# Sparse attention layer: output weights folded into the values, 128 queries a tile, band and mask added on VectorE

## The chip, the cores and the metric

One core of a Trainium2 chip runs the whole program, one launch. The time is that of the device in microseconds, the median of the runs; a profile of one more execution shows where it goes. TensorE's granted clock is given as a share of 2.4 GHz: 0.50 is 1.2 GHz.

## The reference

Four layers on an image tensor of 4 x 56 x 56 tokens with 128 channels: window attention, channel attention, sparse attention with an expert layer, self-attention with a recurrence. The change touches the sparse attention of the third:

```python
def _spike_indicators(x, Ws, bs):          # which positions ever fire
    cur_t = jnp.swapaxes(x @ Ws + bs, 0, 1)
    def step(mem, c):
        mem = decay * mem + c
        spk = mem >= THRESHOLD
        return jnp.where(spk, 0.0, mem), spk.astype(jnp.float32)
    ...
local = (j <= i) & (j >= i - 128)
mask = (local | (j % 64 == 0) | (j < 4)) & spike_bool[None, :]
Q, K, V = x @ Wq + bq, x @ Wk + bk, x @ Wv + bv
w = nan_to_num(softmax(where(mask, Q K^T * scale, -inf)))
out = (w @ V) @ Wo + bo                    # added to the residual
```

`x` is the layer-normed residual. All is float32. A query sees up to 129 keys before and at its place, and 52 global keys of its image (49 multiples of 64 and positions 1 to 3), where the column has fired.

## The kernel before

Tensors lie channels first: `resid` is [128, 12544]. `TILE` is 112 tokens, `CHUNK` four of them (448), 28 tiles and 7 chunks an image. A float32 matmul runs as two instructions, each with its own load of the stationary operand. Engines work through lists of steps; `pipelined(eng, count, ops)` gives each operation a lag, and an engine does in round s the operation of item s - lag, in the order written. All waits are counts on semaphores.

The sparse layer is `sparse_attention`, in three blocks with a barrier between each two.

1. **First stage.** `Norm` (mean by a matmul with `mean_w`, centre on VectorE, square and log/exp on ScalarE, variance by a matmul, multiply on VectorE) chunk by chunk. TensorE's `project` gives the current of each token, four matmuls per chunk with one column (L1074), `take_current` copies them (L1092). GpSimd keeps the normed chunk in `q_t` (L1063).
2. **Middle stage.** VectorE finds which positions fire by 24 rounds of a scan (L1263) and a gate (L1259). Beside it ScalarE stages a chunk of `q_t` in `normed` (L1324), TensorE makes q, k (L1346, L1349) and the values (L1353), ScalarE copies them out, GpSimd adds `bv` (L1183) and stores the values to DRAM, `v_dram` (L1188). The weights are loaded at the start of this stage. At the end come the check of the scan (`count`, L1359), the sum over images, and the mask through DRAM into `local_mask` and `every_mask`.
3. **The loop** over 112 tiles. TensorE: `scores` of 240 local and 52 global keys, with the band added by a bf16 identity product (L1445) and the masks by one-row products (L1446, L1450); `turn`, three transposes (L1457); `product` with the values (L1466); `project` with `wo` (L1473). ScalarE: `take_query` (L1486), `exponential` (L1492), `copy_mixed` (L1498). VectorE: `normalise` (L1516, L1519, L1521), `largest` (L1507, L1511), `copy_turned` (L1527), `add` to the residual (L1533). SP loads the values of a tile into one of two slots when the tile two before has left them, with three small loads more where an image begins.

VectorE's order and its lags in the loop:

```python
pipelined(dve, TILES, [(1, normalise), (0, largest), (2, copy_turned), (4, add)])
```

Other layers hold operations like the new ones: the window layer adds its bias on VectorE and takes the largest in one instruction (`tensor_tensor_reduce`, L642, then L649), and a bias to its values out of PSUM (L405); the channel layer scales 128x128 values by a per-row factor on VectorE (L965) while GpSimd adds to the residual (L1007).

## Time and profile before

| what | before |
|---|---|
| median of 3 runs | 3376.17 us (3374.24 to 3378.56) |
| the profiled execution, its own time | 3368.16 us |
| its span | 3366.5 us |
| mean granted clock | 0.945 |
| PE busy | 2995.6 us (89%) |
| DVE busy | 2365.0 us (70%) |
| ACT busy | 1808.8 us (54%) |
| POOL busy | 765.9 us (23%) |
| DMA | 246.49 MB, mean 73 GB/s |

PE is TensorE's matmuls, PEld its weight loads, DVE VectorE, ACT ScalarE, POOL GpSimd, SP the engine that issues most transfers. Times inside the profile are counted from the start of its span. L1443 is line 1443 of the kernel. In a row, `out<-in` names the tiles, `128x448` is partitions by elements, `x8` means eight instructions merged; brackets hold the idle time before an instruction and what ended it.

### The profile page before, as it was taken

The page shows a single profiled execution, that of the slowest core. Times are in us where ns is not written, and L with a number is a line of the kernel's source. Part 1 is how long each engine was busy: PE and PEld are TensorE (multiplying, and loading weights), DVE is VectorE, ACT ScalarE, POOL GpSimd, SP SyncE. Part 2 cuts the span into 40 slices and gives each one's busy share as a digit, 9 for nine tenths or more (in the row PEclk, how much of TensorE's full clock was granted, in tenths as well). Part 3 has the DMA queues.
Part 4 walks back from the last instruction along what each step waited for, and adds up shares of the span by engine and source line. Part 5 has one row for each costly group of instructions (what it writes and reads, how often), then busy time and mean ns, then how long its engine had stood idle before and what let it go on. Part 6 is the DMA issues. An engine that isn't in the chain of part 4 may idle for free. (4 is left out here: it accounts for less than half of the span.)

```text
span 3366.5 us, 67113 instructions
## 1 busy us (share of the span) xinstructions
PE 2995.6 (89%) x17112; PEld 2150.5 (64%) x17112; DVE 2365.0 (70%) x6973; ACT 1808.8 (54%) x4355; POOL 765.9 (23%) x837
## 2 busy tenths in 40 slices
PE   6799988799999998779999667759989989999887
PEld 4577765455555554547776344339878879888556
DVE  4599976687878783637776742658888888888653
ACT  2599972455555554553334611445555555555474
POOL 5488861133333322250000000210020020020100
PEclk9799999799999999899999889879999999999898
DMA  8522226110101000021111037472231231212101
GB/s 247 169 67 66 67 56 184 44 31 17 31 17 31 16 16 0 16 74 42 46 47 29 0 128 278 144 239 70 64 106 52 71 101 58 81 51 61 35 0 76
DMA packets 289823, 246.49 MB, mean 73 GB/s; under 512 B 57078, under 2 KB 264909, under 8 KB 287818
## 3 DMA queue, kind: packets, MB, share of 16 engines
q1 hardware_dynamic: 282922, 221.09, 21.9%
q0 software_dynamic: 6800, 24.22, 2.5%
q8 instruction: 43, 0.70, 0.1%
q14 instruction: 58, 0.48, 0.0%
HBM read 175.36 MB, written 80.17 MB: 76 GB/s over the span
## 5 line engine op out<-in xcount | busy, mean ns | idle before, releaser
L2289 ACT ACTIVATE self_whole<-self_score_ps,self_shift 128x448 f32<-128x448 f32 (+1 forms) x700 | 444.5, 635 | 409.2 <-PE self_score_ps L2211 386.5
L927 PE MATMUL chan_out_ps<-chan_probs,chan_scaled 128*128 128x448 f32 (+1 forms) x1400 | 644.7, 544 | 10.8 <-ACT chan_part L991 9.6
L2211 PE MATMUL self_score_ps<-self_query_t,self_key_t 128*128 128x448 f32 (+1 forms) x2100 | 552.4, 372 | 36.5 <-DMA self_key_t<-self_zt 36.0
L2230 PE MATMUL self_out_ps<-self_probs,self_key 128*128 128x448 f32 (+1 forms) x2100 | 547.8, 370 | 10.9 <-DVE self_probs L2332 10.8
L948 DVE TENSOR_SCALAR_CACHE_REDUCE chan_probs<-chan_score_ps 128x448 f32<-128x448 f32 (+1 forms) x700 | 426.9, 621 | 153.2 <-PE chan_score_ps L916 137.7
L916 PE MATMUL chan_score_ps<-chan_g_row,chan_f_cols 96*128 96x448 f32 (+1 forms) x700 | 493.1, 712 | 20.8 <-DMA chan_values<-hh_scratch 17.3
L2332 DVE TENSOR_TENSOR self_probs<-self_whole,self_probs 128x448 fp32r<-128x448 f32 (+1 forms) x700 | 453.5, 648 | 23.9
L2211 PEld LDWEIGHTS self_score_ps<-self_query_t,self_key_t 128*128 128x128 f32 x2100 | 394.2, 190 | 85.1 <-issue 49.8
L2230 PEld LDWEIGHTS self_out_ps<-self_probs,self_key 128*128 128x128 f32 (+1 forms) x2100 | 394.4, 189 | 55.9 <-DVE self_probs L2332 11.8
L985 ACT ACTIVATE chan_probs<-chan_probs,chan_neg_max 128x3136 f32<-128x3136 f32 (+1 forms) x100 | 291.0, 2910 | 206.7 <-DVE chan_neg_max L955 206.7
L2330 DVE CAST self_probs<-self_whole 128x448 fp32r<-128x448 f32 (+1 forms) x700 | 291.5, 416 | 140.6 <-ACT self_whole L2289 127.7
L927 PEld LDWEIGHTS chan_out_ps<-chan_probs,chan_scaled 128*128 128x128 f32 (+1 forms) x1400 | 263.7, 191 | 170.3 <-issue 140.0
L1007 POOL TENSOR_TENSOR resid<-resid,chan_part 128x448 f32<-128x448 f32 x196 | 221.0, 1135 | 519.6 <-ACT chan_part L991 519.5
L569 POOL TENSOR_TENSOR window_probs<-window_probs,window_row_inv 112x560 f32<-112x560 f32 x224 | 247.3, 1120 | 70.6 <-DVE window_row_inv L655 70.6
L916 PEld LDWEIGHTS chan_score_ps<-chan_g_row,chan_f_cols 96*128 96x128 f32 (+1 forms) x700 | 134.0, 192 | 166.1 <-issue 111.9
L683 ACT ACTIVATE window_probs<-window_probs,window_neg_max 112x280 f32<-112x280 f32 x448 | 231.0, 520 | 14.1 <-DVE window_neg_max L649 14.1
L642 DVE CUSTOM_DVE_ANT_0 window_probs<-window_score_ps,window_bias 112x280 f32<-112x280 f32 x448 | 184.2, 445 | 6.3 <-issue 4.8
L596 PE MATMUL window_turned_ps<-ident,window_probs 112*100 112x112 f32 x1344 | 174.7, 267 | 4.8 <-POOL window_probs L569 2.3
L991 ACT ACTIVATE chan_part<-chan_out_ps 128x448 f32<-128x448 f32 x196 | 103.1, 532 | 130.8 <-PE chan_out_ps L927 129.1
L596 PEld LDWEIGHTS window_turned_ps<-ident,window_probs 112*100 112x100 f32 x1344 | 133.5, 131 | 30.9 <-issue 19.8
L2138 POOL DMA_DIRECT2D self_inverse_row<-self_inverse_t x3 | 1.6, 549 | 632.3 <-ACT self_inverse_t L2301 632.3
L2289 ACT ACTIVATION_READ_ACCUMULATOR self_whole<-self_score_ps,self_shift 128x1 f32 (+1 forms) x700 | 134.5, 192 | 0.0
(305 smaller groups left out, 4818.4 us busy)
## 6 DMA issues: line engine op xcount, KB each, us to landing
expert_mlp_w<-in_weight SPq DMA_DIRECT2D x32, 1024.0 KB, 10.0
self_key_t<-self_zt SPq DMA_DIRECT2D x192, 128.0 KB, 2.2
self_key<-self_z SPq DMA_DIRECT2D x192, 128.0 KB
window_values<-window_strip SPq DMA_DIRECT2D x112, 150.0 KB
self_zt<-self_in_zt SPq DMA_DIRECT2D x28, 448.0 KB, 3.1
self_z<-self_in_z SPq DMA_DIRECT2D x28, 448.0 KB, 4.0
self_query_t<-self_zt SPq DMA_DIRECT2D x28, 448.0 KB, 4.2
window_strip<-window_v POOLq DMA_DIRECT2D x16, 630.0 KB, 7.6
```

Source lines behind the costliest of these rows:

```text
L569: nc.gpsimd.tensor_tensor(part, part, inverse, ALU.mult).then_inc(probs_done, 1)
L596: mm = nc.tensor.transpose(turned_ps[:, h % 2, x * TILE:(x + 1) * TILE], probs[:, u, h, x * LOT:(x + 1) * LOT], ident[0:TILE, 0:TILE])
L683: e = nc.scalar.activation(probs[:, u, h, 0:KEYS], probs[:, u, h, 0:KEYS], ACT.Exp, bias=neg_max[:, u, h:h + 1], accum_out=row_sum[:, u, h ...
L916: nc.tensor.matmul(score_ps[0:rows_of(t), k % SBANKS, 0:CHUNK], f_cols[:, u, at:at + rows_of(t)], g_row[:, image_of(t) % 2, c * CHUNK:(c + ...
L927: mm = nc.tensor.matmul(out_ps[:, n % 2, 0:CHUNK], scaled[0:rows_of(t), u, m, :], probs[0:rows_of(t), u, m, c * CHUNK:(c + 1) * CHUNK], st ...
L948: nc.vector.tensor_scalar(probs[rows, u, m, c * CHUNK:(c + 1) * CHUNK], score_ps[rows, k % SBANKS, 0:CHUNK], -1.0, None, ALU.mult, ALU.min ...
L985: nc.scalar.activation(probs[rows, u, m, :], probs[rows, u, m, :], ACT.Exp, bias=neg_max[rows, u, m:m + 1], scale=-1.0, accum_out=row_sum[ ...
L2211: mm = nc.tensor.matmul(score_ps[:, c, 0:CHUNK], key_t[:, u, k, :], query_t[:, q, bass.ds(b % 2 * N + (c0 + c) * CHUNK, CHUNK)], start=(x ...
L2230: mm = nc.tensor.matmul(out_ps[:, c, 0:CHUNK], key[0:rows, u, k, :], probs[0:rows, u, q, c, :], start=(first and x == 0), stop=(last and x ...
L2289: nc.scalar.activation(whole[0:rows, c, :], score_ps[0:rows, c, 0:CHUNK], ACT.Exp, bias=shift[0:rows, 0:1], accum_out=sums[0:rows, u, c:c ...
L2330: nc.vector.tensor_copy(probs[0:rows, u, 0, c, :], whole[0:rows, c, :]).then_inc(hi_done, 1)
L2332: nc.vector.tensor_tensor(probs[0:rows, u, 1, c, :], whole[0:rows, c, :], probs[0:rows, u, 0, c, :].bitcast(FP32), ALU.subtract)\
```

## The change

In the first stage the weights are joined: `wv` and `bv` are turned and multiplied by `wo`, so that `joint_w` = Wv Wo with Ws as column 129 and `joint_b` = bv Wo. One product per 112 tokens then gives the projected value and the current; VectorE takes both out (`take`), and SP stores the values from this stage. The join happens in steps 3 and 4 of the pipeline. All weights are loaded here.

The middle stage keeps only the scan and the q and k products, which read `q_t` directly; ScalarE waits for both of a chunk before it writes q over `q_t`.

The loop takes 128 queries a tile, 25 tiles an image (the last one starts at the image's last 128 tokens and adds only its new part), written out without a hardware loop. Before it, the mask is spread to 128 partitions once (`mask_wide`), by one-row products into PSUM and copies on ScalarE and VectorE. Per tile GpSimd adds band and mask into one of three `masked_band` buffers; VectorE adds this to the scores while it copies them to SBUF and takes the largest; the exponential works in place; ScalarE copies the turned weights; the product with the joined values is the output. Values stand in a ring of six pieces of 128 rows; global values in a buffer per image.

```diff
-    LOCAL = WINDOW + TILE
+    ROWS = C
+    PER_IMAGE = -(-N // ROWS)
+    MTILES = B * PER_IMAGE
+    LOCAL = WINDOW + ROWS
...
+            def store(i, u, first, last):
+                sp.wait_ge(value_out, i + 1)
+                row = i * CHUNK + (i // CPI + 1) * WINDOW
+                sp.dma_start(v_dram[bass.ds(row, CHUNK), :].rearrange("(t p) c -> p t c", p=TILE),
+                             value[:, u, :, :]).then_inc(stored[u], 16)
+            paced(sp, CHUNKS, store)
...
+            def join_weights(i, u):
+                if isinstance(i, int) and i == TURN_AT:
+                    pe.wait_ge(weights, 5 * 16)
+                    nc.tensor.transpose(turn_ps[:, 0:C], wv[:, :], ident[:, :])
+                    nc.tensor.transpose(turn_ps[:, C:C + TILE], bv[:, :], ident[0:TILE, 0:TILE])\
+                        .then_inc(weights_turned, 1)
+                if isinstance(i, int) and i == JOIN_AT:
+                    pe.wait_ge(weights_copied, 2)
+                    nc.tensor.matmul(turn_ps[:, 2 * C:3 * C], wv_t[:, :], wo[:, :], start=True, stop=True)
+                    nc.tensor.matmul(turn_ps[0:TILE, 3 * C:4 * C], bv_t[:, :], wo[:, :], start=True, stop=True)\
+                        .then_inc(joint_done, 1)
...
+                if isinstance(i, int) and i == 0:
+                    pe.wait_ge(joint_out, 2)
                 pe.wait_ge(norm.normed_done, i + 1)
                 at_least(pe, current_out, i - 1)
+                at_least(pe, value_out, i - 1)
...
-                    mm = nc.tensor.matmul(current_ps[:, u, t:t + 1], norm.normed[:, u, t * TILE:(t + 1) * TILE],
-                                          ws[:, :], start=True, stop=True)
-                mm.then_inc(current_done, 1)
-            norm.tensor_steps(pe, project)
+                    at = t % 2 * W1
+                    mm = nc.tensor.matmul(value_ps[:, u, t // 2, at:at + W1],
...
+            def take(i, u):
+                if isinstance(i, int) and i == 0:
+                    dve.wait_ge(joint_out, 2)
+                dve.wait_ge(value_done, i + 1)
+                pairs = value_ps[:, u, :, 0:2 * W1].rearrange("p h (t c) -> p h t c", c=W1)
+                nc.vector.tensor_scalar(by_token[:, bass.ds(i * 4, 4)].rearrange("p (h t) -> p h t", h=2),
+                                        pairs[:, :, :, C], bs[:, 0:1], None, ALU.add).then_inc(current_out, 1)
+                if not (isinstance(i, int) and i < 2):
+                    dve.wait_ge(stored[u], 8 * (i - u))
+                nc.vector.tensor_tensor(value[:, u, :, :].rearrange("p (h t) c -> p h t c", h=2),
+                                        pairs[:, :, :, 0:C],
+                                        joint_b[:, :].unsqueeze(1).unsqueeze(1).to_broadcast([TILE, 2, 2, C]),
+                                        ALU.add).then_inc(value_out, 1)
+            used = ((value_done, 1), (kept, 1))
...
             def copy_out(i, u):
                 act.wait_ge(q_done, i + 1)
+                act.wait_ge(k_done, i + 1)
                 nc.scalar.activation(q_t[:, bass.ds(i * CHUNK, CHUNK)], qk_ps[:, u, 0, 0:CHUNK], ACT.Identity,
...
+            pipelined(act, CHUNKS, [(0, copy_out)])
...
             def project(i, u):
-                pe.wait_ge(staged, i + 1)
                 at_least(pe, q_out, i - 1)
...
+                nc.tensor.matmul(qk_ps[:, u, 0, 0:CHUNK], wq[:, :], q_t[:, bass.ds(i * CHUNK, CHUNK)],
+                                 start=True, stop=True).then_inc(q_done, 1)
                 at_least(pe, k_out, i - 1)
...
+                nc.tensor.matmul(qk_ps[:, u, 1, 0:CHUNK], wk[:, :], q_t[:, bass.ds(i * CHUNK, CHUNK)],
+                                 start=True, stop=True).then_inc(k_done, 1)
...
+        for n in range(MTILES):
+            at_least(pool, biased, n - 2)
+            start = start_of(n)
+            nc.gpsimd.tensor_tensor(masked_band[:, n % 3, 0:LOCAL], band[:, :], mask[:, start:start + LOCAL], ALU.add)                .then_inc(band_done, 1)
...
+        def scores(n):
+            u, b, start, window = n % 2, n // PER_IMAGE, start_of(n), window_of(n)
+            at_least(pe, biased, n - 1)
+            if n == 0:
+                pe.wait_ge(mask_out_act, len(ACT_SPANS))
+                pe.wait_ge(mask_out_dve, len(DVE_SPANS) + 4)
+            query = q_t[:, b * N + start:b * N + start + ROWS]
             s = score_ps[:, u, :]
...
+            nc.tensor.matmul(s[:, 0:LOCAL], query, k_t[:, window:window + LOCAL], start=True, stop=True)
+            nc.tensor.matmul(s[:, LOCAL:COLS], query, k_every[:, b, :], start=True, stop=True)                .then_inc(scores_done, 1)
+        def turn(n):
+            u = n % 2
             pe.wait_ge(probs_done, n + 1)
             at_least(pe, turned_out, n - 1)
             for x in range(3):
...
+                mm = nc.tensor.transpose(turned_ps[:, u, x * ROWS:(x + 1) * ROWS],
+                                         probs[:, n % 4, x * C:(x + 1) * C], ident[:, :])
             mm.then_inc(turned, 1)
...
+        def product(n):
+            u, b = n % 2, n // PER_IMAGE
             pe.wait_ge(turned_out, n + 1)
...
             at_least(pe, added, n - 1)
...
+            for x, piece in enumerate(pieces_of(n)):
+                pe.wait_ge(values_in[piece % RING], 16 * (piece // RING) + 16)
...
+                nc.tensor.matmul(out_ps[:, u, 0:ROWS], values[:, piece % RING, :], weights_t[:, u, x, :],
+                                 start=(x == 0), stop=False)
+            pe.wait_ge(every_in[b % 2], 32 * (b // 2) + 32)
+            nc.tensor.matmul(out_ps[:, u, 0:ROWS], every_values[:, b % 2, :], weights_t[:, u, 2, :],
+                             start=False, stop=True).then_inc(out_done, 1)
...
+        for k, (a, z) in enumerate(SPANS[:6]):
+            nc.tensor.matmul(mask_bank(k)[:, 0:z - a], ones_row[:, :], local_mask[0:1, a:z], start=True, stop=True)                .then_inc(mask_done, 1)
+        pe.wait_ge(mask_out_dve, len(DVE_SPANS))
+        a, z = LAST_SPAN
+        nc.tensor.matmul(out_ps[:, 1, 0:z - a], ones_row[:, :], local_mask[0:1, a:z], start=True, stop=True)
+        nc.tensor.matmul(out_ps[:, 1, z - a:z - a + GLOBALS], ones_row[:, :], every_mask[:, :], start=True, stop=True)            .then_inc(mask_done, 1)
+        for s in range(MTILES + 3):
+            if s < MTILES:
+                scores(s)
+            if 0 <= s - 2 < MTILES:
+                turn(s - 2)
+            if 0 <= s - 3 < MTILES:
+                product(s - 3)
...
+        def exponential(n):
+            u = n % 4
             act.wait_ge(neg_done, n + 1)
-            at_least(act, turned, n - 1)
-            at_least(act, inv_done, n - 1)
-            nc.scalar.activation(probs[:, u, 0:COLS], score_ps[:, u, 0:COLS], ACT.Exp, bias=neg_max[:, u:u + 1],
+            nc.scalar.activation(probs[:, u, 0:COLS], probs[:, u, 0:COLS], ACT.Exp, bias=neg_max[:, u:u + 1],
                                  scale=SCALE, accum_out=row_sum[:, u:u + 1]).then_inc(exp_done, 1)
...
+        def copy_turned(n):
+            u = n % 2
+            act.wait_ge(turned, n + 1)
             at_least(act, out_done, n - 1)
-            nc.scalar.activation(mixed[:, u, :], mixed_ps[:, u, 0:TILE], ACT.Copy).then_inc(mixed_out, 1)
...
+            nc.scalar.activation(weights_t[:, u, :, :].rearrange("p x n -> p (x n)"), turned_ps[:, u, 0:3 * ROWS],
+                                 ACT.Copy).then_inc(turned_out, 1)
+        for k, (a, z) in enumerate(ACT_SPANS):
+            act.wait_ge(mask_done, k + 1)
+            nc.scalar.activation(mask[:, a:z], mask_bank(k)[:, 0:z - a], ACT.Copy).then_inc(mask_out_act, 1)
+        for s in range(MTILES + 2):
+            if 0 <= s - 2 < MTILES:
+                copy_turned(s - 2)
+            if s < MTILES:
+                exponential(s)
...
+        def add_band(n):
+            u = n % 4
+            dve.wait_ge(scores_done, n + 1)
+            at_least(dve, turned, n - 3)
+            dve.wait_ge(band_done, n + 1)
+            nc.vector.memset(gate[:, :], 0.0)
+            nc.vector.tensor_tensor_reduce(probs[:, u, 0:COLS], score_ps[:, n % 2, 0:COLS], masked_band[:, n % 3, :],
+                                           1.0, -3e38, ALU.add, ALU.max, row_max[:, u:u + 1]).then_inc(biased, 1)
+            dve.wait_ge(biased, n + 1)
+            nc.vector.tensor_scalar(neg_max[:, u:u + 1], row_max[:, u:u + 1], NEG / 10, -SCALE, ALU.max, ALU.mult)\
+                .then_inc(neg_done, 1)
+        def add(n):
             dve.wait_ge(out_done, n + 1)
...
+            skip = n % PER_IMAGE * ROWS - start_of(n)
+            start = n // PER_IMAGE * N + start_of(n)
+            at = resid[:, start + skip:start + ROWS]
+            nc.vector.scalar_tensor_tensor(at, out_ps[:, n % 2, skip:ROWS], bo[:, 0:1], at, ALU.add, ALU.add)\
                 .then_inc(added, 1)
...
+        for s in range(MTILES + 3):
+            if 0 <= s - 1 < MTILES:
+                normalise(s - 1)
+            if s < MTILES:
+                add_band(s)
+            if 0 <= s - 3 < MTILES:
+                add(s - 3)
```

## Rows read from the trace of the kernel before

**Rows 1.** Busy times by stretch, us and (instructions), then granted clock, DMA share, GB/s.
```profile
1318.00:1401.00 83.00, 71.11 (x339) 44.95 (x338) 39.01 (x85) 48.97 (x86) 17.33 (x30) 0.90 0.00 0
1401.00:1508.00 107.00, 75.35 (x340) 48.36 (x340) 45.24 (x69) 59.56 (x112) 57.19 (x60) 0.88 0.26 67
1508.00:1530.00 22.00, 19.73 (x75) 14.02 (x76) 11.20 (x34) 5.11 (x19) 1.49 (x3) 0.53 0.11 31
1530.00:1817.00 287.00, 280.33 (x1943) 224.96 (x1942) 211.53 (x753) 106.05 (x429) 0.00 (x0) 0.99 0.17 47
```
**Rows 2.** Instructions in order of time (start, duration), one tile of the loop.
```profile
1655.08 0.57 PE L1443 MATMUL sparse_score_ps<-sparse_k_t,sparse_query 128*112 x2
1655.49 0.27 PE L1445 MATMUL sparse_score_ps<-sparse_band,sparse_ident_half 112*112 112x240 bf16 x1
...
1655.92 0.40 PE L1448 MATMUL sparse_score_ps<-sparse_k_every,sparse_query 128*112 x2
...
1656.40 0.51 PE L1457 MATMUL sparse_turned_ps<-ident,sparse_probs 112*128 112x112 f32 x3
1656.75 0.83 PE L1466 MATMUL sparse_mixed_ps<-sparse_weights_t,sparse_values 128*128 128x112 f32 x6
1657.42 0.39 PE L1473 MATMUL sparse_out_ps<-sparse_mixed,sparse_wo 128*128 128x112 f32 x2
1657.64 0.57 PE L1443 MATMUL sparse_score_ps<-sparse_k_t,sparse_query 128*112 x2
...
1656.10 0.15 DVE L1516 TENSOR_SCALAR sparse_row_inv<-sparse_row_sum 112x1 f32<-112x1 f32 x1 [0.29 <-ACT sparse_probs L1492]
...
1656.49 0.37 DVE L1521 TENSOR_SCALAR sparse_probs<-sparse_probs,sparse_row_inv 112x292 f32<-112x292 f32 x1
1656.77 0.46 DVE L1507 TENSOR_REDUCE sparse_row_max<-sparse_score_ps 112x1 f32<-112x292 f32 x1
```
**Rows 3.** Order of time, TensorE, a chunk of the middle stage.
```profile
1422.73 0.92 PE L1349 MATMUL sparse_fire_qk_ps<-sparse_fire_normed,sparse_fire_wk 128*128 128x448 f32 x2
1423.48 1.04 PE L1353 MATMUL sparse_fire_value_ps<-sparse_fire_wv,sparse_fire_normed 128*112 128x128 f32 x8
1424.35 0.92 PE L1346 MATMUL sparse_fire_qk_ps<-sparse_fire_normed,sparse_fire_wq 128*128 128x448 f32 x2
```
**Rows 4.** Order of time, TensorE, first and last product of that stage.
```profile
1415.04 1.83 PE L1346 MATMUL sparse_fire_qk_ps<-sparse_fire_normed,sparse_fire_wq 128*128 128x448 f32 x2 [15.50 <-ACT sparse_fire_normed L1324]
...
1497.16 0.19 PE L1359 MATMUL sparse_fire_count_ps<-sparse_fire_ones,sparse_fire_apart 112*1 112x1 f32 x2
```
**Rows 5.** Order of time, TensorE, a chunk of the first stage.
```profile
1341.12 0.85 PE L1074 MATMUL sparse_in_current_ps<-sparse_in_ws,sparse_ln_normed 128*112 128x1 f32 x8
1341.87 0.99 PE L128 MATMUL sparse_ln_var_ps<-sparse_ln_squared,mean_w 128*128 128x448 f32 x2
```
**Rows 6.** One line of VectorE, the window layer: min/median/max ns, first and last start.
```profile
L405 DVE TENSOR_TENSOR window_in_value<-window_in_value_ps,window_in_v_bias x28: 673/692/693, 23.1 to 114.4; 112x512 f32<-112x512 f32 x28
```
**Rows 7.** One line of VectorE, the spike scan.
```profile
L1263 DVE TENSOR_TENSOR_SCAN sparse_fire_charges<-sparse_fire_gate,sparse_fire_wide x24: 857/857/1849, 1409.0 to 1449.0; 112x336 f32<-112x336 f32 x24
```
**Rows 8.** Lines of VectorE and GpSimd, the channel layer.
```profile
L965 DVE TENSOR_SCALAR chan_scaled<-chan_values,chan_row_inv x100: 278/1004/1239, 610.8 to 1294.0; 128x128 f32<-128x128 f32 x96, 64x128 f32<-64x128 f32 x4
...
L1007 POOL TENSOR_TENSOR resid<-resid,chan_part x196: 1125/1135/1142, 633.5 to 1319.4; 128x448 f32<-128x448 f32 x196
```
**Rows 9.** Order of time, VectorE, the window layer.
```profile
125.98 0.44 DVE L642 CUSTOM_DVE_ANT_0 window_probs<-window_score_ps,window_bias 112x280 f32<-112x280 f32 x1
...
126.46 0.17 DVE L649 TENSOR_SCALAR window_neg_max<-window_row_max 112x4 f32<-112x4 f32 x1
```
**Rows 10.** Order of time, VectorE and ScalarE, first tile of the loop.
```profile
1513.32 0.15 DVE L1511 TENSOR_SCALAR sparse_neg_max<-sparse_row_max 112x1 f32<-112x1 f32 x1
...
1513.51 0.50 ACT L1492 ACTIVATE sparse_probs<-sparse_score_ps,sparse_neg_max 112x292 f32<-112x292 f32 x1 [0.47 <-DVE sparse_neg_max L1511]
...
1514.14 0.15 DVE L1516 TENSOR_SCALAR sparse_row_inv<-sparse_row_sum 112x1 f32<-112x1 f32 x1 [0.66 <-ACT sparse_probs L1492]
```

309 lines of the change are left out of this document (132 added, 177 removed).

## The prediction

> **What bounds the kernel now.** I read the busy time of three stretches of the sparse layer first, then the order of instructions inside each, and last the prices of like operations in other layers.
>
> The layer takes about 497 us of the span in three stages [rows 1]: normalisation (83 us, 1318 to 1401), projections beside the spike scan (107 us, to 1508), and the loop over 112 tiles of 112 queries (309 us, to 1817). In the loop TensorE is busy 280.33 of 287 us: it is the bound, the others sit at 74% and 37%. One tile goes from 1655.08 to 1657.64, so 2.56 us, with nothing between [rows 2]. 112 such tiles are 287 us; the other 22 us are the start, where the granted clock is 0.53, fill and drain, and waits for values where an image begins. In the middle stage all is paced by a chunk: q and k products 0.75 us each, values 0.87 us more [rows 3]; with its waits a chunk comes to 2.9 us (82 us from 1415.0 to the count product at 1497.2, over 28) [rows 4]. In the first stage a chunk takes 2.33 us, TensorE back to back, 0.75 of it the eight current products [rows 5].
>
> **The first stage: +8 us.** Each current product now has 129 columns, so eight of them cost what eight value products cost: 0.87 instead of 0.75 [rows 3, 5], 28 x 0.12 = 3.4 us. VectorE gets one tensor_tensor of 112x512 out of PSUM per chunk, 0.69 us [rows 6]; its chunk becomes about 2.1 us, still below TensorE's 2.45. Bounds: 0 if it all hides, 0.3 per chunk if TensorE waits for that copy; I take 0. The join of the weights (two transposes, two products, four copies, in steps 3 and 4) lies in the slow start: between 0, hidden by the normalisation's own latency, and 5; I take 1.5. VectorE now waits for five weight transfers instead of two, but the first mean no longer waits for any; I take 0. At the end a 224 KB store has to land after the last value: up to 4 us, part under the turn of the currents; I take 3. SP has only stores queued there. Sum 3.4 + 1.5 + 3 = 8, bounds +3 and +15.
>
> **The middle stage: -53.5 us.** Weights are there already, so the first product moves from 1415.0 [rows 4] to the stage's start, about 1401.3. Values, ScalarE's staging copies, GpSimd's bias and the stores are gone; q and k remain: 28 x 1.5 = 42 us, plus 2.3 for a start at the low clock. TensorE is done at 1445.6 instead of 1497.2: -51.5. The other limit is the scan on VectorE. Its first of 24 starts at 1409.0, its last at 1449.0, and one costs 0.857 us alone but up to 1.849 [rows 7]; with GpSimd idle a round is 0.857 and 0.41 for the gate between, 1.27 us, the last scan starts near 1438 and its verdict comes near 1442, before TensorE. The two lie side by side, so neither hides much more than the other gives. The tail behind (verdict, sum, two transfers through DRAM, the strided copies) keeps its 6.7 us. Then GpSimd's wait for the last store goes: the next stage came 4.1 us after VectorE's last copy, I take 2 off. Bounds: -57, and -45 if the scan keeps its old pace.
>
> **The loop: -80 us.** 100 tiles of 128 queries (25 per image) replace 112.
> TensorE per tile: local scores 0.41 x 256/240 = 0.44; scores of the global keys between 0.22 and their 0.48 to the transposes, I take 0.34; three transposes 0.35 x 128/112 = 0.40; six halves of products 0.67, bounded by the weight loads that stay 128 wide, to 0.70 [rows 2]. Sum 1.86. Gone are the band and the local mask (0.43 together), the global mask (part of that 0.48) and the projection (0.22).
> ScalarE: exponential and the copy of 128x384, about 1.3 us. GpSimd: one tensor_tensor of 128x256 a tile. 448 columns take 1.135 us [rows 8]; by columns 0.65, at most 1.13. It is allowed three tiles ahead, so only its port can matter.
> VectorE has a chain that TensorE hid until now. In program order it does normalise(s-1), add_band(s), add(s-3), and normalise(s-1) needs ScalarE's exponential of add_band(s-1)'s result. So one lap is one tile:
> add_band to neg_max: 0.48 at 280 columns in the window layer [rows 9], 28 columns more, 0.51;
> neg_max to exponential 0.19; exponential to first divide step 0.63 [rows 10], 16 columns more and a source in SBUF instead of PSUM, 0.68;
> from there to the multiply 0.39, from the multiply to the next operation 0.28 [rows 2], with 16 columns and the gate's memset 0.36.
> 0.51 + 0.19 + 0.68 + 0.39 + 0.36 = 2.13 us. The add (0.33 us) lies inside ScalarE's 0.68 and costs nothing; were the exponential free it would cost its 0.33. 2.13 is above TensorE's 1.86, so the loop changes its bound and TensorE idles 0.27 us a tile. Bounds: 1.95, if the source in SBUF and the memset cost nothing and the steps overlap more; 2.45, if a lap also waits for a semaphore of GpSimd or TensorE. I take 2.13.
> Before the laps: memset of 1,536 columns (0.7 us per 768), seven mask spans through TensorE and out by ScalarE and VectorE, first scores; 8.6 us. 99 laps, 211 us. Low clock at the start, where TensorE's tile is above a lap: 4 us (0 to 15, as it was low for 20 us). Drain 5 us. Sum 229 against 309 now: -80, bounds -97 and -48. The values come six pieces deep, one transfer a tile, so the waits at image starts go; that is in the sum. Loads queue on SP only behind earlier users of their slot.
>
> **Sum.** 8 - 53.5 - 80 = -125.5. The profiled execution took 3368.16 us (span 3366.50 and 1.66 around it); it becomes 3242.7. The median of the runs, 3376.17, lies 8.0 above it, so I forecast 3250.7, say 3251. With the bounds of the stages drawn together by chance rather than all on one side: 3225 to 3285.
>
> **A rule weighed.** The multiply of 128x128 by a pointer scalar on VectorE takes 278 ns at best and 1004 in the median beside GpSimd's 1,135 ns additions [rows 8]: it waits for them to end. The Trainium skill, "SBUF — State Buffer", Summary, says the same: a VectorE operation in a 2-port mode and a GpSimd operation exclude each other for the whole instruction. This speaks against putting the band on GpSimd, for the multiply of every tile is of that kind. By the timing of the lap they miss each other: GpSimd starts when add_band is done, about 0.55 us into the lap, and ends at 1.2; the first divide step comes at 1.38 and the multiply at 1.77.
>
> **Rival A, GpSimd blocks VectorE.** If its addition costs the upper 1.13 us and the small divide steps are held too, it ends at 1.73 and each lap grows by 0.35: +35 us, 3285. For it: [rows 8], where most of a hundred such multiplies are held up. Against: the columns are 256, not 448, and the lap leaves a gap after it. If only the multiply is held, nothing is lost. Chance 0.13.
> **Rival B, the slow side: TensorE's clock stays at its lower level in the loop.** The clock was 0.53 in a stretch in which TensorE was busy 19.73 of 22 us [rows 1], so being busy is not enough, and the new loop leaves gaps. At half clock a tile costs 2 x 1.86 = 3.7 us, 100 of them 372 instead of 213, less the 4 us that the forecast has already: +155, 3406, slower. It decides from a lap of 3.40 us on. Against: the middle stage has the clock at 0.88 over all, its cold head included, with TensorE busy 75 of 107 us. Chance 0.04. The Trainium skill, "TensorE: Matmul & The Clock Gate", Part 4, says that transposes do not count as activity for the clock; here a fifth of TensorE's work will be transposes, a seventh is now, and now it holds 0.99.
> **Rival C, no chain.** If VectorE and ScalarE overlap more than the order allows by my reading, TensorE bounds at 1.86: -27, 3224. Chance 0.05.
> **Rival D, the gain of the middle stage is not there** because the scan and its tail set it: +10, 3261; inside the range.
>
> **How the numbers follow.** Forecast with D 0.78, A 0.13, C 0.05, B 0.04. Range 3222 to 3290: it takes in the bounds, C and most of A, and leaves out B and the far part of A. All cases but B are faster by more than 0.2% (about what a measurement of this kernel tells from no change); a mix that ends at no change gets 0.01. Faster 0.95, same 0.01, slower 0.04.
>
> **What would show it.** Right: no TensorE row left for band or masks inside the loop, TensorE's tile at 1.8 to 1.9 us with a gap that ends on the multiply of probs, VectorE waiting for the exponential, one tile every 2.1 us; the middle stage near 53 us; first stage near 91. Wrong: the multiply or the divide steps longer than 0.4 and 0.16 us (A); clock at 0.5 beyond the first 20 us (B); TensorE without gaps (C); the count product waiting for VectorE (D).

## The result: 4.0% faster, near the forecast, with every stage shorter than forecast

The changed kernel takes 3243.59 us (median of 4 runs, 3238.35 to 3248.59), the kernel before, on the same chip, 3377.36 (3374.24 to 3378.66). The ratio is 0.9598, 95% interval 0.9578 to 0.9618: faster by 134 us. The forecast was 3251 in a range of 3222 to 3290. The profiled execution took 3248.59 us, its span 3246.8.

The profile's busy times by stretch, cut at the first instruction of each stage: ahead of the layer, first stage, middle stage, loop, behind the layer. Columns as in [rows 1], the engines in the order PE, PEld, DVE, ACT, POOL.

```profile
0.00:1331.77 1331.77, 1224.08 (x7940) 753.13 (x7940) 987.15 (x3909) 793.22 (x1722) 581.75 (x634) 0.95 0.24 67
1331.77:1417.84 86.07, 72.55 (x343) 47.35 (x343) 54.60 (x117) 48.51 (x85) 16.43 (x30) 0.93 0.33 82
1417.84:1469.41 51.57, 45.00 (x116) 22.34 (x116) 32.25 (x68) 32.48 (x56) 0.23 (x2) 0.93 0.02 3
1469.41:1688.88 219.47, 186.25 (x1308) 165.51 (x1308) 154.31 (x807) 103.72 (x303) 74.60 (x103) 0.98 0.12 35
1688.88:3246.00 1557.12, 1342.65 (x6479) 1074.08 (x6479) 1071.92 (x2125) 797.22 (x1988) 108.69 (x112) 0.94 0.28 87
```

| stage | before, us | forecast | after | change, forecast | change, read |
|---|---|---|---|---|---|
| first | 79.7 | 87.7 | 86.1 | +8 | +6.4 |
| middle | 106.9 | 53.4 | 51.6 | -53.5 | -55.4 |
| loop | 309.3 | 229 | 219.5 | -80 | -89.8 |
| sum | 495.9 | 370 | 357.1 | -125.5 | -138.8 |

TensorE is busy in 186 of the loop's 219 us, where it was busy in nearly all of [rows 1]. The two profiled spans differ by only 119.7 us, not by 138.8. The rest is code that the change doesn't touch: ahead of the layer the changed kernel's execution took 1331.8 us against 1321.3, behind it 1557.9 against 1549.3. Over all kernels of this study the layer begins between 1321.2 and 1332.1 us, so about 10 us of any one span say nothing of the layer. Below I read stages off the traces, and medians only beside them.

One lap of the loop after, in order of time (start, duration, engine, line, idle time before and what ended it). It answers to [rows 2] and [rows 10]:

```profile
1604.67 0.47 DVE L1582 CUSTOM_DVE_ANT_0 sparse_probs<-sparse_score_ps,sparse_masked_band 128x308 f32<-128x308 f32 x1
...
1604.80 0.55 PE L1508 MATMUL sparse_turned_ps<-ident,sparse_probs 128*128 128x128 f32 x3 [0.26 <-DVE sparse_probs L1573]
...
1605.18 0.61 PE L1518 MATMUL sparse_out_ps<-sparse_weights_t,sparse_values 128*128 128x128 f32 x4
1605.19 0.15 DVE L1586 TENSOR_SCALAR sparse_neg_max<-sparse_row_max 128x1 f32<-128x1 f32 x1
1605.23 0.73 POOL L1469 TENSOR_TENSOR sparse_masked_band<-sparse_band,sparse_mask_wide 128x256 f32<-128x256 f32 x1 [1.34 <-DVE sparse_row_max L1582]
1605.26 0.34 DVE L1594 SCALAR_TENSOR_TENSOR resid<-sparse_out_ps,sparse_bo,resid 128x128 f32<-128x128 f32 x1
1605.38 0.55 ACT L1544 ACTIVATE sparse_probs<-sparse_probs,sparse_neg_max 128x308 f32<-128x308 f32 x1 [1.05 <-DVE sparse_neg_max L1586]
...
1605.63 0.39 PE L1521 MATMUL sparse_out_ps<-sparse_weights_t,sparse_every_values 128*128 128x128 f32 x2
...
1605.85 0.60 PE L1500 MATMUL sparse_score_ps<-sparse_k_t,sparse_q_t 128*128 128x256 f32 x2
1605.93 0.47 ACT L1551 ACTIVATE sparse_weights_t<-sparse_turned_ps 128x384 f32<-128x384 f32 x1
1606.05 0.15 DVE L1568 TENSOR_SCALAR sparse_row_inv<-sparse_row_sum 128x1 f32<-128x1 f32 x1 [0.45 <-ACT sparse_probs L1544]
...
1606.24 0.17 DVE L1571 RECIPROCAL sparse_row_inv<-sparse_row_inv 128x1 f32<-128x1 f32 x1
1606.29 0.32 PE L1501 MATMUL sparse_score_ps<-sparse_k_every,sparse_q_t 128*128 128x52 f32 x2
1606.44 0.38 DVE L1573 TENSOR_SCALAR sparse_probs<-sparse_probs,sparse_row_inv 128x308 f32<-128x308 f32 x1
1606.75 0.47 DVE L1582 CUSTOM_DVE_ANT_0 sparse_probs<-sparse_score_ps,sparse_masked_band 128x308 f32<-128x308 f32 x1
```

The lap goes from one maximum (L1582) to the next, 1604.67 to 1606.75, 2.08 us; over all 100 tiles it is 2.075. It consists of the chain that was forecast: maximum to its negative 0.52, to the exponential 0.19, to the clamp (L1568) 0.67, to the multiply (L1573) 0.39, to the next maximum 0.31. TensorE waits before its transposes, and the multiply ends that wait. GpSimd works from 1605.23 to 1605.96, and the clamp comes 0.09 later. The granted clock is 0.50 to 1480.00 and 1.00 from there to 1686, although TensorE has gaps in every lap.

The end of the middle stage, same columns; it answers to [rows 4] and [rows 7]:

```profile
1454.74 0.86 DVE L1301 TENSOR_TENSOR_SCAN sparse_fire_charges<-sparse_fire_gate,sparse_fire_wide 112x336 f32<-112x336 f32 x1
...
1458.50 0.16 DVE L1324 TENSOR_TENSOR sparse_fire_apart<-sparse_fire_apart,sparse_fire_unsettled 112x1 f32<-112x1 f32 x1
...
1461.50 0.92 PE L1378 MATMUL sparse_fire_qk_ps<-sparse_q_t,sparse_wk 128*128 x2
...
1462.34 0.19 PE L1383 MATMUL sparse_fire_count_ps<-sparse_fire_ones,sparse_fire_apart 112*1 112x1 f32 x2
1462.57 0.14 DVE L1326 CAST sparse_fire_count<-sparse_fire_count_ps 1x1 int32<-1x1 f32 x1 [3.91 <-PE sparse_fire_count_ps L1383]
...
1468.45 0.15 DVE L1354 COPY sparse_k_every<-sparse_k_t 128x12 f32<-128x12 f32 x1
...
1469.41 0.19 POOL L1460 MEMSET sparse_ones_row<- 1x128 bf16 x1 [51.34 <-POOLq L88]
```

q and k products go by 1.50 us a chunk to the end. The scan's verdict is ready at 1458.66, but the count product stands behind the last k product on TensorE; VectorE waits 3.91 us for it. Rival D asked for the opposite, TensorE waiting for the scan.

The end of the first stage:

```profile
1411.86 0.21 DVE L1161 TENSOR_SCALAR sparse_in_by_token<-sparse_in_value_ps,sparse_in_bs 112x4 f32<-112x4 f32 x1
...
1413.23 0.69 DVE L1165 TENSOR_TENSOR sparse_in_value<-sparse_in_value_ps,sparse_in_joint_b 112x512 f32<-112x512 f32 x1 [1.16 <-DMA sparse_v<-sparse_in_value]
1413.84 0.26 DVE L1174 COPY sparse_current<-sparse_in_turn_ps 112x112 f32<-112x112 f32 x1
1417.84 0.10 POOL L1238 MEMSET sparse_fire_ones<- 112x1 f32 x1 [7.80 <-POOLq L88]
```

The last values wait 1.16 us for a slot whose store is still on its way, and from VectorE's last copy (1414.10) to the next stage 3.7 us pass, in which the last stores land. Before, that distance was 1.2 us.

### The profile page after: what moved, and what is told of

It is laid out like the page before. It is cut to its first block and busy times, and to the rows that moved or that the text cites. A ratio compares the mean times of both kernels' runs of the same rounds, so it can differ in the third digit from the quotient of the medians.

```text
span 3246.8 us, 62438 instructions
## 1 busy us (share of the span) xinstructions
PE 2870.5 (88%) x16186; PEld 2062.4 (64%) x16186; DVE 2300.2 (71%) x7026; ACT 1775.2 (55%) x4154; POOL 781.7 (24%) x881
## 5 line engine op out<-in xcount | busy, mean ns | idle before, releaser
L927 PE MATMUL chan_out_ps<-chan_probs,chan_scaled 128*128 128x448 f32 (+1 forms) x1400 | 651.4, 549 | 10.8 <-ACT chan_part L991 9.6
L916 PE MATMUL chan_score_ps<-chan_g_row,chan_f_cols 96*128 96x448 f32 (+1 forms) x700 | 497.6, 718 | 20.4 <-DMA chan_values<-hh_scratch 17.0
```

Of the source, the lines that this page charges most:

```text
L916: nc.tensor.matmul(score_ps[0:rows_of(t), k % SBANKS, 0:CHUNK], f_cols[:, u, at:at + rows_of(t)], g_row[:, image_of(t) % 2, c * CHUNK:(c + ...
L927: mm = nc.tensor.matmul(out_ps[:, n % 2, 0:CHUNK], scaled[0:rows_of(t), u, m, :], probs[0:rows_of(t), u, m, c * CHUNK:(c + 1) * CHUNK], st ...
```

## The experiments

Lines and numbers of the layer's stages come from each kernel's own trace: "lap" is the distance of the negatives of the maximum, first to last, over 99. The kernels are edits of the changed one. In their diffs `...` marks lines left out; an `if` and its one call stand on one line, and a `.then_inc(...)` at the end of a line may be missing.

**1. The chain cut.** Everything behind the exponential comes one tile later:

```diff
 # VectorE
-            if 0 <= s - 1 < MTILES: normalise(s - 1)
+            if 0 <= s - 2 < MTILES: normalise(s - 2)
             if s < MTILES: add_band(s)
-            if 0 <= s - 3 < MTILES: add(s - 3)
+            if 0 <= s - 4 < MTILES: add(s - 4)
 # TensorE: turn(s - 3), product(s - 4); ScalarE: copy_turned(s - 3)
```

> The changed kernel (3243.6 us) with one tile more between the exponential and what reads it: VectorE normalises tile s-2 (was s-1) ahead of the scores of tile s, and the transposes, ScalarE's copy, the products and the addition follow one tile later. Nothing is added or taken away; only the chain VectorE, ScalarE, VectorE within one lap is cut. Chain theory (mine): the lap of 2.07 us falls to what TensorE needs for a tile, 1.81 (0.26 us of it was idle before the transposes), so the 99 laps go from 205.4 to 179 to 186 us, less one extra lap in the drain: 3219 to 3226 us. Rival, TensorE or GpSimd sets the pace anyway: the lap stays at 2.05 to 2.1, 3243 to 3246 us. Second rival, VectorE blocked by GpSimd's addition once its own order shifts: lap 1.95 or more, 3232 or more.

Measured: 3196.66 us (ratio 0.9459, 0.9434 to 0.9483), lap 1.592, loop stage 172.0 us. The chain was the bound, and cutting it gave 47.5 us, twice what I expected, since the lap fell below the 1.81 that I took for TensorE's tile. The lap of 1.592 is a mean: the first twelve laps take 1.28 to 1.53 us, while TensorE has scores ready ahead, and the steady ones 1.61. TensorE in that loop:

```profile
1549.69 0.28 PE L1518 MATMUL sparse_out_ps<-sparse_weights_t,sparse_values 128*128 128x128 f32 x1
1549.81 0.39 PE L1521 MATMUL sparse_out_ps<-sparse_weights_t,sparse_every_values 128*128 128x128 f32 x2
1550.03 0.60 PE L1500 MATMUL sparse_score_ps<-sparse_k_t,sparse_q_t 128*128 128x256 f32 x2
1550.46 0.32 PE L1501 MATMUL sparse_score_ps<-sparse_k_every,sparse_q_t 128*128 128x52 f32 x2
1550.62 0.51 PE L1508 MATMUL sparse_turned_ps<-ident,sparse_probs 128*128 128x128 f32 x3
1550.97 0.61 PE L1518 MATMUL sparse_out_ps<-sparse_weights_t,sparse_values 128*128 128x128 f32 x4
1551.41 0.39 PE L1521 MATMUL sparse_out_ps<-sparse_weights_t,sparse_every_values 128*128 128x128 f32 x2
1551.64 0.38 PE L1500 MATMUL sparse_score_ps<-sparse_k_t,sparse_q_t 128*128 128x256 f32 x1
```

The starts give the tile: local scores 0.43, global scores 0.16, three transposes 0.35, products 0.44 and 0.23, together 1.61. Over a stretch of the loop it has no idle time left:

```profile
1470.00:1625.00 155.00, 155.00 (x1252) 149.89 (x1253) 144.59 (x775) 109.17 (x292) 69.50 (x96) 1.00 0.16 45
```

The 1.81 that I had read off the changed kernel held the time from the global scores (L1501) to the transposes, in which TensorE already waited for the multiply: 0.59 us there against 0.16 here. The profile's idle time before the transposes, 0.26, is only its last part.

**2. GpSimd twice as long.** A second addition of the same operands into a tile that nobody reads:

```diff
             nc.gpsimd.tensor_tensor(masked_band[:, n % 3, 0:LOCAL], band[:, :], mask[:, start:start + LOCAL], ALU.add)
+            at_least(pool, band_done, n - 1)
+            nc.gpsimd.tensor_tensor(twice[:, n % 2, :], band[:, :], mask[:, start:start + LOCAL], ALU.add)
```

> The changed kernel with GpSimd's addition of band and mask done twice for each tile (the second into a tile that nobody reads): GpSimd then works from 0.55 to some 2.0 us into a lap of 2.07 instead of to 1.29, so that it lies beside VectorE's two divide steps and its multiply (1.38 to 2.14). By my reading the two engines only miss each other in the changed kernel, and whether an overlap costs anything was left open. If the shared path lets one engine in at a time: the multiply waits or is slowed, lap up by 0.2 to 0.5 us, 3264 to 3293 us, VectorE's rows L1568, L1571 and L1573 longer or later. If it doesn't: lap 2.07 to 2.09 as before, 3243 to 3246 us.

Measured: 3239.78 us (ratio 0.9583, 0.9556 to 0.9610), lap 2.088, loop stage 220.8 against 219.5. The second addition does overlap the clamp, the reciprocal and the first half of the multiply, and costs 0.013 us a lap:

```profile
1600.29 0.73 POOL L1472 TENSOR_TENSOR sparse_twice<-sparse_band,sparse_mask_wide 128x256 f32<-128x256 f32 x1
...
1600.43 0.15 DVE L1572 TENSOR_SCALAR sparse_row_inv<-sparse_row_sum 128x1 f32<-128x1 f32 x1 [0.45 <-ACT sparse_probs L1548]
...
1600.62 0.16 DVE L1575 RECIPROCAL sparse_row_inv<-sparse_row_inv 128x1 f32<-128x1 f32 x1
...
1600.82 0.39 DVE L1577 TENSOR_SCALAR sparse_probs<-sparse_probs,sparse_row_inv 128x308 f32<-128x308 f32 x1
```

The multiply is 0.20 us old when GpSimd ends, and ends 0.19 us after it. So this run shows that the small steps aren't held. One multiply of the hundred, in the first laps, began 0.05 us ahead of a second addition and took 0.95 us; experiment 7 looks at that case.

**3. Band and masks back on TensorE.** The maximum and the exponential read the scores from PSUM again, GpSimd adds nothing, the mask preamble is gone:

```diff
-            nc.tensor.matmul(s[:, 0:LOCAL], query, k_t[:, window:window + LOCAL], start=True, stop=True)
-            nc.tensor.matmul(s[:, LOCAL:COLS], query, k_every[:, b, :], start=True, stop=True)
+            nc.tensor.matmul(s[:, 0:LOCAL], query, k_t[:, window:window + LOCAL], start=True, stop=False)
+            nc.tensor.matmul(s[:, 0:LOCAL], ident_half[:, :], band[:, :], start=False, stop=False)
+            nc.tensor.matmul(s[:, 0:LOCAL], ones_row[:, :], local_mask[0:1, start:start + LOCAL], start=False, stop=True)
+            nc.tensor.matmul(s[:, LOCAL:COLS], query, k_every[:, b, :], start=True, stop=False)
+            nc.tensor.matmul(s[:, LOCAL:COLS], ones_row[:, :], every_mask[:, :], start=False, stop=True)
```

> The changed kernel with band and masks put back on TensorE (three more matmuls a tile, as the kernel before had them, VectorE's maximum read from the scores alone, GpSimd without additions); 128 queries a tile, folded weights and the middle stage stay. My theory: TensorE's tile is 1.81 plus some 0.55 to 0.65 for the three matmuls and TensorE bounds the loop again: lap 2.35 to 2.45, 99 laps 233 to 243 us instead of 205; the mask preamble of 8.6 us shrinks by some 5: 3266 to 3276 us. Rival, the chain still bounds and taking masks off TensorE brought nothing: lap 2.0 to 2.1, 3236 to 3241 us.

Measured: 3271.15 us (ratio 0.9672, 0.9647 to 0.9696), lap 2.424, loop stage 250.5 us, TensorE busy 170.00 of 170 us. As expected in size, but from other parts. The mean has laps at the low clock in it: the granted clock is 0.50 until 1489.7 here, 15 us into the laps, and laps 3 to 5 take 2.97, 4.25 and 3.98 us. The steady lap is 2.38. So the three matmuls cost 0.77 us on a tile of 1.61, not 0.6 on 1.81. From start to start they take 0.21, 0.21 and 0.12 themselves; the pair of global scores, now behind a one-row product, takes 0.36 instead of 0.16.

In the whole change this part is worth 31 us of the loop's 90; the other 59 lie between the old loop and this one. No run takes these 59 apart. By the laps of the two traces they are 12 tiles fewer (12 x 2.56 = 31), a steady tile that is 0.18 us shorter with 128 queries than the old one with 112 (2.56 to 2.38, 99 of them, 18), the projection's 0.22 among it, and 9 us of long laps where images 2 to 4 began.

**4. The ends of two stages.** The value tile and its semaphores live in the layer's scope, so the wait for the stores moves to the loop's loads; two small products are queued earlier:

```diff
-            pipelined(pe, CHUNKS, [(0, project)])
+            pipelined(pe, CHUNKS - 2, [(0, project)])
             ...
             nc.tensor.matmul(count_ps[0:1, 0:1], apart[:, :], ones[:, :], start=True, stop=True).then_inc(count_done, 1)
+            project(CHUNKS - 2, 0)
             ...
             nc.tensor.matmul(sum_ps[0:TPI, 0:TILE], image_sum[:, :], fired[:, :], start=True, stop=True)
+            project(CHUNKS - 1, 1)
```

> The changed kernel with the ends of two stages altered. (a) The values' staging tile and their semaphores outlive the first stage, so that the wait for the last stores stands before the loop's first load of values and no longer at the end of the first stage; (b) in the middle stage the one-column product of the verdict and the sum of fired tokens are queued before the last two chunks' products. Theory: (a) the 3.7 us between VectorE's last copy and the next stage fall to 0.8 to 1.3, the first stage ends 2.4 to 2.9 us sooner (my term of 3 for the landing); (b) VectorE's wait of 3.9 us for that product goes, the middle stage ends 2.5 to 3.3 us sooner. Together 3237 to 3239 us. Rival for (a): the wait comes back before the loop or as slower scans, 0 gained. Rival for (b): the copies of keys after TensorE's last product hold the end, 0 to 1 gained.

Measured: 3228.01 us (ratio 0.9559, 0.9529 to 0.9589). First stage 84.3 us (1.8 less), middle stage 48.1 (3.5 less), loop 219.5 (the same). The stages account for 5.3 of the 15.6 us between the medians; nothing in the layer's traces shows the rest, which is of the size by which the code outside the layer varies (the layer begins at 1322.3 here, at 1331.8 in the changed kernel's trace). (b) holds with a little more than expected. (a) gave less than 2.4: the wait for the slot ahead of the last value remains. VectorE's last copy is followed by the next stage after 1.5 us instead of 3.7; what lies ahead of it was 0.5 us longer.

**5. The projection put back, first try.** One more hop a tile, with ScalarE's new copy queued behind the exponential:

```diff
+            if 0 <= s - 4 < MTILES: project(s - 4)     # TensorE, last of a step
             if s < MTILES: exponential(s)
+            if 0 <= s - 4 < MTILES: copy_mixed(s - 4)  # ScalarE
```

> The changed kernel with the output projection's step put back into every tile: the three products go to a tile of their own, ScalarE copies it, one more 128 x 128 matmul (with the identity as its weights, since the values hold the folded weights already) writes what VectorE adds. It undoes the folding in the loop alone. Chain theory: TensorE's tile grows from 1.60 us (its lap where the chain was cut) by 0.22 to some 1.85, still below the chain's 2.07; lap 2.07 to 2.10, loop stage 219.5 to 222 us, so that folding brought the loop nothing as the kernel stands. Rival, each matmul taken off shortens the lap: lap 2.3, loop stage 242 us.

Measured: 3334.03 us in one run, lap 3.009, loop stage 314.4 us. Neither expectation: 0.93 us more a lap, with TensorE busy only 69 of 100 us.

```profile
1602.98 0.55 ACT L1557 ACTIVATE sparse_probs<-sparse_probs,sparse_neg_max 128x308 f32<-128x308 f32 x1 [0.23 <-DVE sparse_neg_max L1607]
...
1603.53 0.26 ACT L1571 ACTIVATE sparse_mixed<-sparse_mixed_ps 128x128 f32<-128x128 f32 x1
...
1603.84 0.49 PE L1532 MATMUL sparse_out_ps<-sparse_mixed,ident 128*128 128x128 f32 x2 [0.94 <-ACT sparse_mixed L1571]
...
1604.36 0.35 DVE L1615 SCALAR_TENSOR_TENSOR resid<-sparse_out_ps,sparse_bo,resid 128x128 f32<-128x128 f32 x1 [1.42 <-PE sparse_out_ps L1532]
...
1604.63 0.14 DVE L1589 TENSOR_SCALAR sparse_row_inv<-sparse_row_sum 128x1 f32<-128x1 f32 x1
...
1604.81 0.16 DVE L1592 RECIPROCAL sparse_row_inv<-sparse_row_inv 128x1 f32<-128x1 f32 x1
```

The exponential of tile s now releases the copy of tile s-4, that the projection, that VectorE's addition, and only behind the addition in VectorE's queue comes the clamp that starts the next lap. No data goes this way round; the queues do. The edit had built a longer ring than the one it was to test.

**6. The same with the copy ahead of the exponential.**

```diff
-            if s < MTILES: exponential(s)
             if 0 <= s - 4 < MTILES: copy_mixed(s - 4)
+            if s < MTILES: exponential(s)
```

> The kernel with the output projection's step put back, its lap of 3.01 us being a ring of its own (ScalarE's copy of the mixed tile queued behind the exponential, TensorE's projection behind the copy, VectorE's addition behind that and ahead of the next normalisation). Here the copy stands ahead of the exponential in ScalarE's queue; nothing else differs. If the ring was the whole loss: TensorE's 1.60 + 0.22 us lie below the chain, lap 2.07 to 2.15, loop stage 220 to 227 us. If an added matmul costs its own time: lap 2.3 or more.

Measured: 3247.51 us in one run, lap 2.160, loop stage 229.4 us. So the ring of 5 was most of the loss, but the result lies just above the first theory's 2.15 and 227. The first twelve laps take 2.07 to 2.08 us, as without the projection; the steady ones take 2.17, and the trace shows another ring of the queues there:

```profile
1549.89 0.49 PE L1532 MATMUL sparse_out_ps<-sparse_mixed,ident 128*128 128x128 f32 x2
...
1551.36 0.49 ACT L1564 ACTIVATE sparse_weights_t<-sparse_turned_ps 128x384 f32<-128x384 f32 x1 [0.81 <-PE sparse_turned_ps L1512]
...
1552.07 0.30 PEld L1532 LDWEIGHTS sparse_out_ps<-sparse_mixed,ident 128*128 128x128 f32 x2 [0.27 <-ACT sparse_mixed L1571]
```

On TensorE the next scores and transposes stand behind the projection, ScalarE's copy of the turned weights waits for the transposes, the copy of the mixed tile stands behind it, and the next projection waits for that copy: 2.18 us from one to the next. In the changed kernel the step that the fold of the weights takes out is thus worth 0.10 us of a steady lap. Where TensorE bounds, its 0.22 us should count; no run here shows that.

**7. GpSimd twice as long with the chain cut.** Experiments 1 and 2 together.

> The kernel with the chain cut (lap 1.59 us) and GpSimd's addition done twice a tile: GpSimd is then busy 1.46 of 1.6 us, beside all of VectorE's work, which fills the lap too. If the shared path admits one engine at a time: VectorE needs 1.6 us and GpSimd 1.46 us of it, lap 2.2 to 3 us. If only single operations of VectorE are slowed (the multiply's longest was 505 against 381 ns in the kernel with the chain cut): lap 1.6 to 1.75. If not at all: lap 1.59 to 1.62, loop stage 172 to 175 us.

Measured: 3208.42 us in one run, lap 1.768, loop stage 189.5 us. The second reading was nearest (its lap ended at 1.75), and the trace says which operation pays: the multiply (L1577), the others of VectorE unchanged. Its mean of 609 ns hides two kinds: 57 of the 100 take about 381 ns (two of them 0.48 us), in laps of 1.53 us mostly, and 43 take 0.88 to 0.98 us, in laps of about 2.08. A long one:

```profile
1550.92 0.73 POOL L1470 TENSOR_TENSOR sparse_masked_band<-sparse_band,sparse_mask_wide 128x256 f32<-128x256 f32 x1 [0.66 <-DVE sparse_row_max L1586]
...
1551.58 0.93 DVE L1577 TENSOR_SCALAR sparse_probs<-sparse_probs,sparse_row_inv 128x308 f32<-128x308 f32 x1
1551.61 0.73 POOL L1472 TENSOR_TENSOR sparse_twice<-sparse_band,sparse_mask_wide 128x256 f32<-128x256 f32 x1
```

It begins while the first addition has 0.07 us to go, waits through the second as well, which ends at 1552.34, and ends itself at 1552.51. It also goes the other way: 50 of GpSimd's 200 additions take 0.87 to 0.89 us instead of 0.73, each of them one that began some 0.09 us behind a multiply of 0.38 us.

**8. and 9. Candidates.** Experiments 1 and 4 together, and a shorter preamble in the loop stage (the mask's last piece has PSUM banks of its own, TensorE waits for the ones alone):

```diff
-        pe.wait_ge(constants, 3)
+        pe.wait_ge(constants, 1)
             ...
-        pe.wait_ge(mask_out_dve, len(DVE_SPANS))
-        nc.tensor.matmul(out_ps[:, 1, 0:z - a], ones_row[:, :], local_mask[0:1, a:z], start=True, stop=True)
+        nc.tensor.matmul(last_ps[:, 0, 0:z - a], ones_row[:, :], local_mask[0:1, a:z], start=True, stop=True)
```

> A candidate: the chain cut, the ends of two stages altered, and the loop's preamble shortened (TensorE's broadcast of the mask waits for GpSimd's first memset alone instead of three, the last of its pieces has banks of its own, ScalarE copies that piece). By the stages read so far: first stage 84.3 us, middle 48.1, loop 172.0 less 2.8 of the preamble's 9.1 = 169; against the changed kernel 1.8 + 3.5 + 47.5 + 2.8 = 55.6 less, 3188 us. Rival: a shorter preamble gains nothing, since GpSimd's first sums of band and mask wait for its memset of the probabilities and its own queue: 3191.

Measured: 3185.07 us (ratio 0.9415, 0.9391 to 0.9440). Stages 84.0, 48.1, 170.0: 55.0 us less than the changed kernel, 55.6 expected. The preamble to the first negative went from 9.1 to 6.9 us.

The other candidate has VectorE's steps woven: clamp of s-2, maximum of s, reciprocal of s-2, negative of s, multiply of s-2.

> The same candidate with VectorE's small steps woven: the clamp of the sums of tile s-2 ahead of the maximum of tile s, the reciprocal and the multiply after it, so that no step follows directly on the one it waits for. If TensorE bounds the lap where the chain is cut (its rows show no gap at 1.59 to 1.60 us): no change, lap 1.59 to 1.60, 3186 to 3190 us. Rival, VectorE's own row of dependent steps bounds it (0.30 + 0.52 + 0.14 + 0.26 + 0.18 + 0.20 us make 1.60 as well): lap 1.4 to 1.5, loop stage 10 to 18 us shorter, 3172 to 3180 us.

Measured: 3195.18 us (ratio 0.9434, 0.9409 to 0.9460), lap 1.705, loop stage 181.8: slower than the plain order, which neither theory had. (The medians of the two candidates are 10 us apart and their intervals just overlap; the loop stages, 181.8 against 170.0 us, decide it.) The trace explains it:

```profile
1550.68 0.73 POOL L1469 TENSOR_TENSOR sparse_masked_band<-sparse_band,sparse_mask_wide 128x256 f32<-128x256 f32 x1 [0.98 <-DVE sparse_row_max L1582]
1550.71 0.87 DVE L1594 TENSOR_SCALAR sparse_probs<-sparse_probs,sparse_row_inv 128x308 f32<-128x308 f32 x1
...
1551.51 0.34 DVE L1602 SCALAR_TENSOR_TENSOR resid<-sparse_out_ps,sparse_bo,resid 128x128 f32<-128x128 f32 x1
```

The multiply starts 0.03 us after GpSimd's addition, which ends at 1551.41; the multiply ends at 1551.58, so it lasts 0.87 instead of 0.38 us, in 95 of the 100 tiles, and VectorE has almost no idle time left (busy 147.93 of 150 us, 1470 to 1620).

**10. The woven order, out of GpSimd's way.** One wait more:

```diff
             at_least(pool, biased, n - 2)
+            at_least(pool, probs_done, n - 4)
```

> The candidate with VectorE's steps woven lost 12 us against the one with them in a row, and its trace shows why: the multiply of the probabilities now starts 0.03 us after GpSimd's addition and takes 874 ns instead of 381, ending some 0.18 us after the addition ends, each time. This kernel is the same but for one wait: GpSimd's addition for a tile also waits for a multiply, so that it starts right behind one and has 1.2 us until the next. If the collision was the whole loss: the multiply is back at 381 ns, and the lap is 1.59 to 1.60 (TensorE bounds it) or 1.4 to 1.5 (VectorE's row of steps bound it): loop stage 169 to 171 us or 152 to 160, in all 3183 to 3189 or 3168 to 3178 us. If something else in the woven order costs: the lap stays at 1.7.

Measured: 3181.61 us (ratio 0.9413, 0.9393 to 0.9434), the fastest kernel here, level with the plain candidate. Lap 1.591, loop stage 170.5 us. The multiply is back:

```profile
L1595 DVE TENSOR_SCALAR sparse_probs<-sparse_probs,sparse_row_inv x100: 379/381/383, 1468.6 to 1626.1; 128x308 f32<-128x308 f32 x100
```

So the collision was the whole loss of the woven order. Over 1470 to 1620 TensorE is busy 150.00 of 150 us and VectorE 128.91, and the steady lap is 1.61 us, the same as in the plain candidate and in experiment 1: with TensorE at 1.61 us a tile the order of VectorE's steps has nothing left to give. The full row of TensorE alone would not have shown this, for it reads 149.72 of 150 us in the woven candidate too, whose lap is 1.71; matmul records overlap and cover short waits.

## Why the prediction was right, point by point

**The sum.** The stages gave 138.8 us where 125.5 were forecast, each of them on the same side. That the medians differ by only 134 us, and the forecast missed by 7, owes some 5 us to the code outside the layer, which varies by 10: that part is luck.

**First stage, +8: +6.4.** Up to VectorE's last value the stage is 2.6 us longer, by the last current 77.5 us into the stage before and 80.1 after; I had 3.4 for the products and 1.5 for the join. The products cost 0.88 for eight in the steady part (0.87 taken), but a chunk grew from 2.33 to only 2.38 us, because the variance products behind them took 0.75 us from start to start instead of 0.83. The join cost nothing: the first normalised chunk comes 13.9 us into the stage, 14.0 before, and the first current, which lies behind the join, 20.4 against 20.5. The slow start hid it, the lower bound. Waiting for five weight transfers cost nothing, as taken: VectorE's first operation comes 5.4 us into the stage, 5.6 before. The landing and what stands ahead of it cost 3.8 us instead of 3; experiment 4 (a) took 1.8 of it away.

**Middle stage, -53.5: -55.4.** The 28 pairs at 1.50 us, the start at the low clock and the scan's round of 1.27 us (1.263 read) came out as worked out, and TensorE was last, 3.9 us behind the verdict. My figure for that distance (1445.6 against 1442) was 3.6. The mis-sized term is "I take 2 off" for GpSimd's store wait: the next stage comes 0.8 us after VectorE's last copy, 4.1 before, so 3.3. Rival D, by which the scan and its tail set the stage, is settled too: with the count product queued earlier (experiment 4) the stage became 3.5 us shorter, so the tail had been held by TensorE's queue, not by the scan.

**Loop, -80: -89.8.** The mechanism held: the bound moved from TensorE to the chain VectorE, ScalarE, VectorE. By terms: preamble 8.6 us forecast, 8.6 read (1469.41 to the first maximum at 1478.01); laps 211 forecast, 205.4 read; low clock 4 forecast, none read; drain 5 forecast, 5.5 read. The lap's mis-sized term is "from the multiply to the next operation 0.36": it is 0.31, because the gate's memset, which I added, runs beside the maximum (0.52 + 0.19 + 0.67 + 0.39 + 0.31 = 2.08). The low clock cost nothing because it ended about 1480.0, one lap in, while TensorE had only scores to do; that first lap already takes 2.07. In experiment 3, where it lasted 15 us into the laps, it cost 4.1 us. The preamble's 8.6 came out to the digit, but the prediction doesn't show how its parts add up to it.

**Rival A: the mechanism is real, and the kernel misses it by timing,** which is what the weighed rule left. The [rows 8] reading was right in kind: the multiply by a pointer scalar out of SBUF into SBUF is held by GpSimd. GpSimd's addition takes 0.73 us and lies 0.56 to 1.29 us into the lap. The multiply never starts during it in the changed kernel (381 ns each), begins 0.20 us ahead of an addition's end in experiment 2 (385 ns), and with or just ahead of one in 7, at times, and in the woven candidate (609 and 874 ns in the mean). The clamp, the reciprocal, the maximum and VectorE's addition, which read PSUM or one column, kept their lengths beside it in 7 (144, 164, 472, 340 ns; 154, 164, 473, 340 in the changed kernel). The Trainium skill, "SBUF — State Buffer", Summary, has whichever of the two issues second blocked until the first finishes. The runs agree, and in both directions: each held multiply in 7 and in the woven candidate ended 0.17 to 0.18 us after the addition did, and in 7 an addition behind a multiply grew by 0.15 us. They add that a multiply which is 0.20 us old when GpSimd ends loses nothing (experiment 2).

**Rival B** didn't come: granted clock 1.00 from 1480.00 to 1686.00 with TensorE's real work at 1.61 of 2.07 us. **Rival C** was priced with a wrong figure. TensorE's tile is 1.61, not 1.86: the global scores take 0.16, not 0.34, and the transposes 0.35, not 0.40. "No chain" would have been 3197, not 3224, outside my range on the low side; experiment 1 is that kernel. The figure didn't spoil the forecast, since the chain lay above either value. It hid how much cutting the chain was worth: 47.5 us, not 27.

## What to carry to other kernels

When work is taken off the engine that bounds, write the ring of dependent steps on the other engines as a sum of start-to-start distances; it is the next bound, and here it told the lap to 3%. One tile more between a step and its reader, at no added work, was then worth a third as much as the whole change. Each queue is a link of such a ring as well: a copy one place later in ScalarE's order cost 0.85 us a lap (3.01 against 2.16). An engine's time per tile is to be read where it has no gaps, not where it waits for its slowest input.

## What the runs showed of the hardware

- VectorE's 128x308 multiply between SBUF tiles: 381 ns alone. Begun 0.03 us behind a GpSimd addition of 0.73 us it took 0.87 us (woven candidate); begun about 0.03 us ahead of one, with another not yet done, 0.93 us (experiment 7). Each ended 0.17 to 0.18 us after the addition. Begun 0.33 us ahead of an addition's end it took 0.50 us (three in experiment 1), and 0.20 us ahead of it 385 ns (experiment 2): its first half costs nothing beside GpSimd.
- The addition can be the one to wait: begun 0.09 us behind a multiply it took 0.88 us instead of 0.73 (50 in experiment 7).
- Successive VectorE operations overlap in the records: the multiply (0.38 us) is followed by the maximum 0.30 to 0.31 us after its start, and a memset of one element costs no place in that.
- A pair of 52-column score matmuls, recorded at 242 ns each, takes 0.16 us from its start to that of the next in the loop without gaps (experiment 1), but 0.36 between two one-row products (experiment 3); three 128-column transposes take 0.35.
- Three bf16 matmuls of 256, 256 and 52 columns (the first with a 128x128 identity, the others with one row of ones as weights) cost 0.77 us a steady tile (2.38 against 1.61), 0.20 of it by the global scores between them.
- The granted clock was 1.00 over the 206 us from 1480 to 1686, in which TensorE waited in every lap (work of 1.61 us in laps of 2.07).
